# Scatter to the experts and gather of their rows written out over 25 blocks; a batch norm in parts, with its shift added to the residual first

### Which function is being tuned?

```python
slot = jnp.where(valid, e_s * CAP + rank, E * CAP)
buf = jnp.zeros((E * CAP + 1, D), x.dtype).at[slot].set(x[tok_s])     # scatter to the experts
...                                                                   # the experts' two matmuls
y_s = jnp.where(valid[:, None], out_buf[jnp.minimum(slot, E * CAP - 1)], 0.0)   # gather of their rows
core = jnp.zeros((N, D), x.dtype).at[tok_s].add(g_s[:, None] * y_s)
y = x + core
mean = jnp.mean(y, axis=0)
var = jnp.mean((y - mean) ** 2, axis=0)
return (y - mean) * jax.lax.rsqrt(var + BN_EPS) * gamma + beta
...
x = x + _L1_gnn_ref(h, ...)                                           # the residual, k.X
```

### What was edited?

In the scatter the copies on VectorE and the ring of rows go: GpSimd starts the transfers straight from `k.Y` with the indices in `k.slot_put`, written out over the 25 blocks. In the gather the copies of indices go as well, and GpSimd waits for the adds of the block whose ring place it takes. VectorE adds the shift to `k.X` ahead of the first gated add. The first sum takes each block as its adds are done. Subtraction, square, scale and residual are cut into five parts of five blocks, and the second sum takes each part as its square is done.

```diff
 # route
-                        dve.wait_ge(s_put[n], i * 32)
-                        nc.vector.tensor_copy(row[:, n:n + 1, :], pick(k.Y, b, slice(None))).then_inc(s_row[n], 1)
-                        nc.vector.tensor_copy(to[:, n:n + 1, :], pick(k.slot_put, b, slice(None))).then_inc(s_row[n], 1)
...
-                with pool.Fori(0, NB // RING) as i:
-                    for n in range(RING):
-                        pool.wait_ge(s_row[n], i * 2 + 2)
-                        pool.sem_inc(s_gate, 1)
-                        for m in range(TOP_K):
-                            nc.gpsimd.indirect_dma_start(
-                                out=k.xbuf, out_offset=bass.IndirectOffsetOnAxis(ap=to[:, n, m:m + 1], axis=0),
-                                in_=row[:, n, :], in_offset=None, bounds_check=MT * P - 1,
-                                oob_is_err=False).then_inc(s_put[n], 16)
+                for b in range(NB):
+                    if b >= RING:
+                        pool.wait_ge(s_put[b % RING], b // RING * 32)
+                    for m in range(TOP_K):
+                        nc.gpsimd.indirect_dma_start(
+                            out=k.xbuf, out_offset=bass.IndirectOffsetOnAxis(ap=k.slot_put[:, b, m:m + 1], axis=0),
+                            in_=k.Y[:, b, :], in_offset=None, bounds_check=MT * P - 1,
+                            oob_is_err=False).then_inc(s_put[b % RING], 16)
 # combine, GpSimd
-                with pool.Fori(0, NB // RING) as i:
-                    for n in range(RING):
-                        pool.wait_ge(s_from[n], i + 1)
+                for b in range(NB):
+                    if b >= RING:
+                        pool.wait_ge(s_add, TOP_K * (b - RING + 1))
                         pool.sem_inc(s_gate, 1)
...
+                            in_offset=bass.IndirectOffsetOnAxis(ap=k.slot_get[:, b, m:m + 1], axis=0)).then_inc(s_get[b % RING], 16)
 # combine, VectorE
-                        dve.wait_ge(s_add, i * (2 * RING))
-                        V.tensor_copy(frm[:, n:n + 1, :], pick(k.slot_get, i * RING + n, slice(None))).then_inc(s_from[n], 1)
...
+                dve.wait_ge(s_gb, 32)
+                c.mark(V.tensor_tensor(k.X[:, :, :], k.X[:, :, :], mid(aff[:, 1, :], NB), ALU.add))
+                for b in range(NB):
+                    dve.wait_ge(s_get[b % RING], (b // RING + 1) * (16 * TOP_K))
+                    for m in range(TOP_K):
+                        if m:
+                            dve.wait_ge(s_add, TOP_K * b + m)
+                        V.scalar_tensor_tensor(out=k.Y[:, b, :], in0=row[:, b % RING, m, :], scalar=k.gate[:, m, b:b + 1],
+                                               in1=k.Y[:, b, :], op0=ALU.mult, op1=ALU.add).then_inc(s_add, 1)
...
-                c.done(V.tensor_tensor(Yf, Yf, mid(mean[:, :], NB), ALU.subtract))
+                dve.wait_ge(s_add, TOP_K * NB)
+                for n in range(RING):
+                    V.tensor_tensor(k.Y[:, parts[n], :], k.Y[:, parts[n], :], mid(mean[:, :], NB // RING), ALU.subtract).then_inc(s_part, 1)
...
-                c.done(V.tensor_tensor(Yf, Yf, mid(var[:, :], NB), ALU.mult))
-                c.done(V.tensor_tensor(Yf, Yf, mid(aff[:, 1, :], NB), ALU.add))
-                c.done(V.tensor_tensor(k.X[:, :, :], k.X[:, :, :], Yf, ALU.add))
+                dve.wait_ge(s_part, RING)
+                for n in range(RING):
+                    V.tensor_tensor(k.Y[:, parts[n], :], k.Y[:, parts[n], :], mid(var[:, :], NB // RING), ALU.mult).then_inc(s_part, 1)
+                for n in range(RING):
+                    dve.wait_ge(s_part, RING + n + 1)
+                    c.mark(V.tensor_tensor(k.X[:, parts[n], :], k.X[:, parts[n], :], k.Y[:, parts[n], :], ALU.add))
 # combine, ScalarE
-                nc.scalar.activation(k.acc[:, :, 0:D], Yf, ACT.Square).then_inc(s_sq, 1)
+                for n in range(RING):
+                    act.wait_ge(s_part, n + 1)
+                    nc.scalar.activation(k.acc[:, parts[n], 0:D], k.Y[:, parts[n], :], ACT.Square).then_inc(s_sq, 1)
 # combine, TensorE
-                for n, (src, wait) in enumerate(((k.Y, (s_add, 2 * NB)), (k.acc, (s_sq, 1)))):
-                    pe.wait_ge(*wait)
-                    nc.tensor.matmul(ps[:, n, 0:D], k.ones[0:LAST, 0:P], src[0:LAST, NB - 1, 0:D], start=True, stop=False)
-                    for b in range(NB - 1):
-                        mm = nc.tensor.matmul(ps[:, n, 0:D], k.ones[:, 0:P], src[:, b, 0:D], start=False, stop=(b == NB - 2))
-                    mm.then_inc(s_sum, 1)
+                for b in range(NB):
+                    pe.wait_ge(s_add, TOP_K * (b + 1))
+                    mm = total(0, b, k.Y)
+                mm.then_inc(s_sum, 1)
+                for b in range(NB):
+                    if b % (NB // RING) == 0:
+                        pe.wait_ge(s_sq, b // (NB // RING) + 1)
+                    mm = total(1, b, k.acc)
+                mm.then_inc(s_sum, 1)
```

More of the change, by code:

```diff
@@ L1295, in route @@
         sem = lambda n: ctx.enter_context(nc.semaphore(tagged(nc, n)))
-        s_row = [sem(f"s_row{n}") for n in range(RING)]
         s_put = [sem(f"s_put{n}") for n in range(RING)]
-        s_gate = sem("s_gate")
-        row = sb("row", [P, RING, D])
-        to = sb("to", [P, RING, 2], I32)
         with nc.Block() as block:
-            @block.vector
-            def _(dve):
-                with dve.Fori(0, NB // RING) as i:
-                    for n in range(RING):
-                        b = i * RING + n
-                        dve.wait_ge(s_put[n], i * 32)
-                        nc.vector.tensor_copy(row[:, n:n + 1, :], pick(k.Y, b, slice(None))).then_inc(s_row[n], 1)
-                        nc.vector.tensor_copy(to[:, n:n + 1, :], pick(k.slot_put, b, slice(None))).then_inc(s_row[n], 1)
             @block.gpsimd
             def _(pool):
-                with pool.Fori(0, NB // RING) as i:
-                    for n in range(RING):
-                        pool.wait_ge(s_row[n], i * 2 + 2)
-                        pool.sem_inc(s_gate, 1)
-                        for m in range(TOP_K):
-                            nc.gpsimd.indirect_dma_start(
-                                out=k.xbuf, out_offset=bass.IndirectOffsetOnAxis(ap=to[:, n, m:m + 1], axis=0),
-                                in_=row[:, n, :], in_offset=None, bounds_check=MT * P - 1,
-                                oob_is_err=False).then_inc(s_put[n], 16)
+                for b in range(NB):
[6 more added lines that the diff above has]
+                            oob_is_err=False).then_inc(s_put[b % RING], 16)
                 for n in range(RING):
@@ L1489, in combine @@
         sem = lambda n: ctx.enter_context(nc.semaphore(tagged(nc, n)))
-        s_from = [sem(f"s_from{n}") for n in range(RING)]
         s_get = [sem(f"s_get{n}") for n in range(RING)]
@@ L1496, in combine @@
         s_bn = sem("s_bn")
+        s_part = sem("s_part")
         s_sq = sem("s_sq")
@@ L1499, in combine @@
         row = sb("row", [P, RING, TOP_K, D])
-        frm = sb("frm", [P, RING, TOP_K], I32)
         aff = sb("aff", [P, 2, D])
@@ L1505, in combine @@
         ps = ctx.enter_context(nc.psum_tensor(tagged(nc, "ps"), [P, 2, 512], F32))
-        Yf = k.Y[:, :, :]
+        parts = [slice(n * (NB // RING), (n + 1) * (NB // RING)) for n in range(RING)]
         with nc.Block() as block:
@@ L1515, in _ @@
             def _(pool):
-                with pool.Fori(0, NB // RING) as i:
-                    for n in range(RING):
-                        pool.wait_ge(s_from[n], i + 1)
+                for b in range(NB):
+                    if b >= RING:
+                        pool.wait_ge(s_add, TOP_K * (b - RING + 1))
                         pool.sem_inc(s_gate, 1)
[L1520 to L1523, removed]
+                    for m in range(TOP_K):
+                        nc.gpsimd.indirect_dma_start(
+                            out=row[:, b % RING, m, :], out_offset=None, in_=k.ybuf,
+                            in_offset=bass.IndirectOffsetOnAxis(ap=k.slot_get[:, b, m:m + 1], axis=0)).then_inc(s_get[b % RING], 16)
             @block.vector
@@ L1527, in _ @@
                 V = nc.vector
-                with dve.Fori(0, NB // RING) as i:
-                    for n in range(RING):
-                        dve.wait_ge(s_add, i * (2 * RING))
-                        V.tensor_copy(frm[:, n:n + 1, :], pick(k.slot_get, i * RING + n, slice(None))).then_inc(s_from[n], 1)
[L1533 to L1540, removed]
-                c = Chain(dve, s_bn)
+                c = Chain(dve, s_bn)
+                dve.wait_ge(s_gb, 32)
+                c.mark(V.tensor_tensor(k.X[:, :, :], k.X[:, :, :], mid(aff[:, 1, :], NB), ALU.add))
+                for b in range(NB):
+                    dve.wait_ge(s_get[b % RING], (b // RING + 1) * (16 * TOP_K))
+                    for m in range(TOP_K):
+                        if m:
```

(29 more changed lines are left out.)

### Where does the old version spend its time?

The page is one execution under the profiler, slowest core; times in us unless marked ns, Lnnn a source line. Parts: engine busy times, 40 slices in busy tenths (PEclk is TensorE's granted clock), DMA queues, the critical chain, the costliest instruction groups (busy, mean ns, idle before and its releaser), DMA issues. The chain is left out here.

```text
span 8614.3 us, 153149 instructions
## 1 busy us (share of the span) xinstructions
PE 5772.8 (67%) x32873; PEld 4638.9 (54%) x33057; DVE 5314.5 (62%) x15225; ACT 3000.2 (35%) x7461; POOL 5327.6 (62%) x5323
## 2 busy tenths in 40 slices
PE   0003445535555955997997998798488878887885
PEld 0003435534345844775775776677366656665664
DVE  8002336664442227776776776776688868886887
ACT  0000100000011213443443444444366646655664
POOL 1777777757713124775775776677277747765774
PEclk9997767767877977998999999999799989998998
DMA  1401123333317952445445445444233433343334
GB/s 70 161 2 36 52 62 101 101 77 104 104 28 251 371 189 71 105 105 89 105 105 91 105 105 88 107 105 99 58 96 94 91 74 94 95 80 87 94 94 71
DMA packets 597319, 865.53 MB, mean 100 GB/s; under 512 B 273716, under 2 KB 411446, under 8 KB 595807
## 3 DMA queue, kind: packets, MB, share of 16 engines
q0 software_dynamic: 233280, 595.84, 29.1%
q1 hardware_dynamic: 363934, 268.70, 10.3%
HBM read 740.80 MB, written 125.29 MB: 101 GB/s over the span
## 5 line engine op out<-in xcount | busy, mean ns | idle before, releaser
L1743 POOL DMA_INDIRECT hs<-tab_agnn,rec x1952 | 1910.2, 979 | 723.6 <-issue 542.7
L2186 POOL DMA_INDIRECT hs<-tab_gat,rec x1464 | 1591.2, 1087 | 622.4 <-issue 425.8
L1809 DVE CUSTOM_DVE_ANT_0 prod<-psG,hs 128x256 f32<-128x256 f32 x1952 | 828.8, 480 | 505.8 <-DMA hs<-tab_agnn,rec 410.2
L1872 PE MATMUL psG<-HN,ohT 128*128 x3904 | 977.3, 392 | 41.8 <-DVE lg L1809 34.7
L2218 DVE TENSOR_REDUCE mt<-psL 128x2 f32<-128x1024 f32 x732 | 862.4, 1217 | 162.2 <-PE psL L2339 103.3
L1889 PE MATMUL psV<-hs,pr 128*128 128x258 f32 x3904 | 937.4, 384 | 0.0
L1826 ACT ACTIVATE prT<-cand,mn 128x512 f32<-128x512 f32 x488 | 352.4, 722 | 1261.6 <-DVE mn L1769 1247.7
L1872 PEld LDWEIGHTS psG<-HN,ohT 128*128 128x128 f32 x3904 | 707.3, 192 | 151.8 <-DVE lg L1809 51.3
L1889 PEld LDWEIGHTS psV<-hs,pr 128*128 128x128 f32 x3904 | 709.6, 192 | 82.5
L2355 PE MATMUL psV<-msg,oh 128*128 128x260 f32 x2928 | 727.7, 393 | 1.7 <-DVE msg L2263 1.4
L782 PE MATMUL psT<-ident,oh 128*128 128x128 f32 x416 | 100.6, 388 | 915.5 <-DVE oh L747 915.5
(11 more groups left out here) (342 smaller groups left out, 12084.4 us busy)
## 6 DMA issues: line engine op xcount, KB each, us to landing
w<-in_L_gnn_w SPq DMA_DIRECT2D x224, 512.0 KB, 5.6
hs<-tab_agnn,rec POOLq DMA_INDIRECT x1952
fwd_d<-acc SPq DMA_DIRECT2D x10, 2730.0 KB
fw<-fwd_d SPq DMA_DIRECT2D x104, 260.0 KB, 2.8
hs<-tab_gat,rec POOLq DMA_INDIRECT x1464
rec<-rec_d SPq DMA_DIRECT2D x1166, 10.0 KB, 1.8
b<-in_L_gnn_b SPq DMA_DIRECT2D x113, 128.0 KB, 6.4
x<-xbuf SPq DMA_DIRECT2D x112, 128.0 KB, 5.9
```

The lines of the kernel that those rows point to most:

```text
L1743: nc.gpsimd.indirect_dma_start(out=hs[:, j, g, :], out_offset=None, in_=k.tab_agnn, in_offset=bass.IndirectOffsetOnAxis(ap=rec[:, j, g, 0: ...
L1809: ins = V.tensor_tensor_reduce(prod[:, h2, g, :], psG[:, bank(j2, half), m, :], hs[:, j2, g, 0:D], hs[:, j2, g, D:D + 1], 0.0, ALU.mult, A ...
L1872: mm = nc.tensor.matmul(psG[:, bank(j1, half), m, :], ohT[:, j1 % 2, 2 * half + m, :], pick(HN, b, slice(None)).rearrange("p a c -> p (a c ...
L2186: nc.gpsimd.indirect_dma_start(out=hs[:, j, g, :], out_offset=None, in_=k.tab_gat, in_offset=bass.IndirectOffsetOnAxis(ap=rec[:, j, g, 0:1 ...
```

### How long did it take before?

| what | value |
|---|---|
| time, median of 3 runs | 8613.78 us (8613.48 to 8619.5) |
| profiled execution: its own time | 8616.01 us |
| profiled execution: span | 8614.3 us |
| mean granted TensorE clock | 0.892 |
| busy: PE, DVE, ACT, POOL | 5772.8, 5314.5, 3000.2, 5327.6 us |
| stretch of the scatter | 2593 to 2664 us of the span |
| stretch of gather and batch norm | 3125 to 3278 us of the span |

### What happened to the run time?

The kernel needs nearly the same time, 0.47% less.

| what | before | after |
|---|---|---|
| time, median | 8613.63 us (8609.35 to 8619.5, 4 runs) | 8571.76 us (8569.93 to 8575.2, 4 runs) |
| profiled execution: its own time, span | 8616.01, 8614.3 us | 8573.56, 8571.9 us |
| mean granted TensorE clock | 0.892 | 0.900 |

The ratio is 0.9953 with a 95% interval of 0.994 to 0.9965: about 42 us faster. A second series of the same two kernels gave 8616.05 and 8570.47 us, ratio 0.995 (0.9933 to 0.9967), about 46 us.

A forecast was written before the change was run, and what follows sets the result against it. Nothing overlaps where the change acts, so pieces were summed: 1 + 18 + 13 + 10 + 6.5 = 48.5 us, less 1 to 2 us for late landing. 8613.8 - 47 = 8567 us, range 8556 to 8580 us.

The forecast's parts named there:

- Scatter without its copies: Scatter on GpSimd: only the first transfer waits for copied indices, so written out it starts about 1 us earlier.
- The stops of the gather: Gather on GpSimd: four waits for index copies between rounds, 19.0 us idle, shrink to 0.3 us each; about 18 us go.
- The early pass that adds the shift to X: Gather start: a 6.8 us pass moves onto VectorE, which catches up; late gamma and beta may cost 1 to 2 us.
- First sum taken block by block behind the adds: Batch norm's first sum: matmuls follow the adds, only the last block is left behind them; 13 us go.
- Second sum started after one fifth of subtraction and square: Batch norm, mean to variance: work in fifths lets TensorE set the end; 26.9 becomes about 17 us, 10 us go.
- The clock: TensorE in the second sum: granted 0.78 over such a sum, with the same climb from 1.2 to 2.4 GHz assumed.
- End without the shift's pass: Batch norm's end: a 6.8 us pass leaves, splitting two passes in five costs a few tenths; 6.5 us go.
- The rival, late instruction fetch in written-out code: Written-out GpSimd and VectorE code: 2 us or more per block, over 100 us, ending near 8670 us; slower given 0.02.

### Why was the prediction right, and the step that failed?

The time was forecast at 8567 us, in a range of 8556 to 8580 us, and measured at 8571.8 us. The main cause of the gain is that waits between engines are gone in a stretch where nothing else runs. Scatter and gather written out alone make the kernel about 21 us faster (ratio 0.9975) and the batch norm in parts alone about 23 us (ratio 0.9974). Between the first gather and the next layer norm they take 19.5 and 23.4 us off, and both with the shift left at the end 42.1 us.

- Scatter without its copies, forecast 1 us: 1.1 us. 50 transfers of 0.97 us with 0.3 us between them filled it before and after; only the first one waited for a copy.
- The stops of the gather, forecast 18 us by the 19.0 us of GpSimd's idle time that VectorE's index copies ended: confirmed, at 17.8 us. With scatter and gather alone written out, first gather to last add fell by 19.8 us, from 85.7 to 65.9 us. Of the 2 us beyond the stops, 1.8 us are shorter gathers. In the kernel before, 13 of the 50 started 0.16 to 0.30 us into a gated add, took 1.01 to 1.14 us and ended 0.82 to 0.84 us after that add; written out, the gathers that started under an add did so in its last 0.11 us, and took 0.95 us.
- The early pass that adds the shift to X was taken as free on VectorE, which would catch up, with 1 to 2 us for gamma and beta landing late. This step failed: the pass cost 5.6 us (first gather to last add 71.5 us, against 65.9 us with the shift back at the end). Gamma and beta landed before 3126 us, about 3 us after the first gather started; the pass stopped GpSimd instead, whose gathers run back to back, so that their delay is not caught up. The gather started 1.1 us into the 6.83 us pass took 6.57 us, against a median of 0.95 (6.76 us in a second profile), and ended 0.82 us after the pass. With the shift back at the end no gather took over 1.02 us. With the pass in its place, as long as before, but beta read from PSUM, five gathers ran under it at 0.95 us, and first gather to last add fell from 71.5 to 66.4 us, with gamma and beta landing as before. So it is neither the length of VectorE's pass that costs, nor the load, but that both inputs of the pass lie in SBUF.
- The Trainium skill, "SBUF — State Buffer", section "Who interferes with whom", says that "A DVE instruction with two SBUF inputs contends with a GpSimd instruction that reads SBUF", and that one with at most one such input, outside the modes that use both ports, does not. The traces agree: 6.57 us with two, 0.94 to 0.95 us with one. Only the start of a gather seems to be open to it: the third gather, started 0.2 us before the pass, was done in 0.95 us. That this start is its reading of the indices was not tested.
- The kernel before already held the hint, in the gathers of up to 1.14 us under its gated adds, and in its third layer. There the first gather started while a VectorE product of two SBUF tensors ran, and took 1.72 us, the one behind it 0.96 us.
- First sum taken block by block behind the adds, forecast 13 us: 13.0 us. One block is left behind the last add.
- Second sum started after one fifth of subtraction and square, forecast 10 us: 10.5 us. The clock was assumed to climb as before. It did climb from 1.2 to 2.4 GHz, but earlier in the sum: the granted clock was 0.50 of full speed in the first 4.2 us and 1.00 from 4.7 us on, in the kernel before 0.50 in the first 6.0 us and 1.00 from 6.5 us on, so that the mean was 0.83 instead of 0.78 and the sum took 13.5 instead of 14.3 us. These 0.8 us are luck, as another run of such a sum, with the shift at the end, was back at 0.78 and 14.3 us.
- End without the shift's pass, forecast 6.5 us: 6.6 us. Set against the 5.6 us in the gather, moving the shift brought little over 1 us.
- The rival, late instruction fetch in written-out code with over 100 us, did not show: the gaps between gathers stayed at 0.3 us.

The five stretches give 46.0 us against 47 forecast. That is closer than the steps were: the early pass cost about 4 us more than forecast, and this was partly made up by gains that nobody had forecast, 1.8 us of shorter gathers, 0.8 us of clock and 0.7 us by which the first gather started sooner behind the load of gamma. The whole kernel showed 42 us in one series and 46 in another. Its other layers wander between runs: those behind the batch norm took 5341.4 and 5334.6 us in two profiles of the changed kernel, 5335.9 and 5337.7 us in two of the kernel before. Whether the change lengthens them by 2 or 3 us stays open.

The hint, in the timeline of the kernel before (start us, us, instruction, idle time before it). First a gather under a gated add, then the one in the third layer:

```profile
3131.70 0.48 DVE L1538 SCALAR_TENSOR_TENSOR Y<-row,gate,Y 128x256 f32 x1 [0.16 <-DVE Y L1538]
3131.95 1.05 POOL L1521 DMA_INDIRECT row<-ybuf,frm  x1 [0.30 <-issue]
...
3323.71 7.10 DVE L1675 TENSOR_TENSOR HN<-H,rnb 128x1280 f32<-128x1280 f32 x5
...
3329.92 1.72 POOL L1743 DMA_INDIRECT hs<-tab_agnn,rec  x1 [9.02 <-DMA rec<-rec_d]
3331.95 0.96 POOL L1743 DMA_INDIRECT hs<-tab_agnn,rec  x1 [0.30 <-issue]
```

The add ends at 3132.18 us and the gather 0.82 us later; the product ends at 3330.81 us and the gather 0.83 us later. It is the same distance as behind the 6.83 us pass, so that the end of VectorE's instruction sets the end of the gather in all three.

### What carries over to other kernels?

Where engines hand work to each other in a stretch of its own, cut the work at the grain of its producer (a block, a fifth) and add up what each hand-over leaves exposed: for the scatter, the stops, both sums and the end this was good to within a microsecond here. An idle VectorE is not free for any work while GpSimd starts indirect transfers: look up whether both inputs of the moved instruction lie in SBUF, and look in the trace for gathers that are long beside such an instruction. A stall of this kind stands in the busy time of one instruction and in no wait, so read the longest beside the mean.

### What did the runs show of the hardware?

- An indirect transfer started by GpSimd under a VectorE TENSOR_TENSOR of 128x6400 f32 with both inputs in SBUF took 6.57 and 6.76 us; with one input in PSUM it took 0.94 to 0.95 us.
- A gather that had started under a VectorE instruction with two inputs in SBUF ended 0.81 to 0.84 us after it, if that is later than its usual 0.95 us: behind the 6.83 us pass (0.82 and 0.81 us), the product in the third layer (0.83 us) and 13 gated adds of 0.48 us in the kernel before.
- A VectorE pass over 128x6400 f32 took 6.82 us with its second input in PSUM and 6.83 us with it in SBUF, so that the move to PSUM costs only the 0.43 us copy.
- The same 50 records of the second sum, behind squares in five parts, took 12.77, 13.17, 13.20, 13.52 and 14.31 us in five profiles, at granted clocks of 0.88, 0.85, 0.85, 0.83 and 0.78. The moment at which the clock rises within so short a stretch differs, between two profiles of the changed kernel too (13.52 and 13.20 us), and was worth up to 1.5 us here.
